# Attention values taken for two rounds at a time, and four rotating PSUM banks in a graph layer

**Profiler page.** The page is one execution under the profiler, slowest core; times in us unless marked ns, Lnnn a source line. Parts: engine busy times, 40 slices in busy tenths (PEclk is TensorE's granted clock), DMA queues, the critical chain, the costliest instruction groups (busy, mean ns, idle before and its releaser), DMA issues.

```text
span 1727.8 us, 45716 instructions
## 1 busy us (share of the span) xinstructions
PE 1708.7 (99%) x14374; PEld 1378.9 (80%) x14374; DVE 1588.7 (92%) x5814; ACT 1368.2 (79%) x5134; POOL 964.1 (56%) x1518
## 2 busy tenths in 40 slices
PE   9899999999999999999999999999999999999997
PEld 7788888888888888888788888888888888888885
DVE  7999999999999999999999999999999999999997
ACT  7787788778878887788778878887888788778876
POOL 2255556555565555556555655556555556555554
PEclk9999999999999999999999999999999999999999
DMA  6777777777777777777777777777777777777775
GB/s 214 197 218 225 223 228 228 223 209 231 232 220 227 219 227 221 220 222 235 217 226 220 232 222 219 226 228 223 229 221 220 226 224 229 225 214 232 220 211 175
DMA packets 276050, 382.59 MB, mean 221 GB/s; under 512 B 25184, under 2 KB 156512, under 8 KB 275680
## 3 DMA queue, kind: packets, MB, share of 16 engines
q1 hardware_dynamic: 275232, 378.64, 74.1%
q10 hardware_dynamic: 576, 1.05, 0.2%
HBM read 212.86 MB, written 166.72 MB: 220 GB/s over the span
## 4 chain that ended last, share of the span: by engine, by line
PE 50%; DMA 1%; DVE 1%; POOL 0%; issue 0%; SPq 0%; ACT 0%; DVEq 0%; POOLq 0%; ACTq 0%
PE ps_w L511 14%; PE ps_w L512 14%; PE ps_w L514 13%; PE ps_s L578 4%; PE ps_o L602 4%; DMA e_t<-blocks 0%; DMA blocks<-e_b 0%; DVE neg_a L916 0%; PE ps_w L628 0%; DVE ln_stats L890 0%; DVE v_sb L874 0%; POOL two_tmp L463 0%; DVE e_b L972 0%; DVE e_sb L962 0%; PE ps_w L620 0%
## 5 line engine op out<-in xcount | busy, mean ns | idle before, releaser
L749 ACT ACTIVATE e_sb<-neg_a,neg_max 128x128 f32<-128x128 f32 x2048 | 793.3, 391 | 159.1 <-DVE neg_max L916 159.1
L916 DVE CUSTOM_DVE_ANT_0 neg_a<-ps_s,adj_sb 128x128 f32<-128x128 f32 x2048 | 442.6, 287 | 68.6 <-PE ps_s L578 68.4
L511 PE MATMUL ps_w<-xt_hi,w_lo 128*128 128x512 f32 x1020 | 414.0, 406 | 0.0
L512 PE MATMUL ps_w<-xt_lo,w_hi 128*128 128x512 f32 x1020 | 400.2, 392 | 0.0
L749 ACT ACTIVATION_READ_ACCUMULATOR e_sb<-neg_a,neg_max 128x1 f32 x2048 | 387.7, 189 | 0.0
L972 DVE STREAM_TRANSPOSE e_b<-e_sb 128x1024 f32<-128x1024 f32 x254 | 316.3, 1245 | 27.2 <-DVE e_sb L962 0.9
L962 DVE SCALAR_TENSOR_TENSOR e_sb<-e_sb,r_inv 128x1024 f32<-128x1024 f32 x256 | 316.3, 1236 | 8.1 <-DVE r_inv L956 0.5
L389 POOL TENSOR_TENSOR o_lo<-o_sb,o_hi 128x512 fp32r<-128x512 f32 x126 | 163.7, 1299 | 285.1 <-ACT o_sb L688 285.1
L924 DVE TENSOR_REDUCE neg_min<-neg_a 128x16 f32<-128x2048 f32 x128 | 292.6, 2286 | 4.4
L514 PE MATMUL ps_w<-xt_hi,w_hi 128*128 128x512 f32 x1020 | 274.0, 390 | 0.0
L511 PEld LDWEIGHTS ps_w<-xt_hi,w_lo 128*128 128x128 f32 x1020 | 191.1, 187 | 64.7 <-issue 25.4
(11 more groups left out here) (117 smaller groups left out, 2622.9 us busy)
## 6 DMA issues: line engine op xcount, KB each, us to landing
blocks<-e_b SPq DMA_DIRECT2D x1016, 128.0 KB, 2.2
e_t<-blocks SPq DMA_DIRECT2D x126, 1024.0 KB, 7.2
x_sb<-x SPq DMA_DIRECT2D x121, 256.0 KB, 4.8
out<-x_sb SPq DMA_DIRECT2D x121, 256.0 KB, 3.7
xt_raw<-xt SPq DMA_DIRECT2D x120, 256.0 KB, 4.8
adj_sb<-adj SPq DMA_DIRECT2D x32, 256.0 KB, 5.0
v_sb<-wk ACTq DMA_DIRECT2D x4, 256.0 KB, 6.6
neg_a<-xt SPq DMA_DIRECT2D x4, 256.0 KB, 5.9
```

The source lines that it names most:

```text
L511: pe.matmul(out, lhs_lo(c), rhs_hi(c), start=(c == 0), stop=False)
L512: pe.matmul(out, lhs_hi(c), rhs_lo(c), start=False, stop=False)
L749: last = act.activation(e_sb[:, i, h, :], neg_a[:, i, h, :], ACT.Exp, scale=-1.0, bias=neg_max[:, i, h:h + 1], accum_out=sums[:, i, h:h + 1])
L916: last = dve.tensor_tensor_reduce(out=neg_a[:, i, h, :], in0=ps_s[h][:, i * NODES:(i + 1) * NODES], in1=adj_sb[:, g % PAIR, i, :], scale=- ...
```

**Starting point.**

| | before |
|---|---|
| median of 3 runs | 1731.02 us |
| profiled execution: own time | 1729.67 us |
| profiled execution: span | 1727.8 us |
| TensorE matmul (PE) busy | 1708.7 us, 99% |
| TensorE weight load (PEld) busy | 1378.9 us, 80% |
| VectorE (DVE) busy | 1588.7 us, 92% |
| ScalarE (ACT) busy | 1368.2 us, 79% |
| GpSimd (POOL) busy | 964.1 us, 56% |
| q1, the queue of SyncE: share of 16 engines | 74.1% |
| granted TensorE clock, mean | 0.998 |

**Reference program.**

```python
# x (128, 128, 512), adj (128, 128, 128), four weights (512, 512)
q, k, v = split_heads(x @ Wq.T), split_heads(x @ Wk.T), split_heads(x @ Wv.T)
a = einsum('bhnd,bhmd->bhnm', q, k) * 512 ** -0.5 + (adj + adj)[:, None]
a = where(any(a != 0, axis=-1, keepdims=True), a, -inf)
p = softmax(a, axis=-1)
p = where(isnan(p), 0.0, p)
o = einsum('bhnm,bhmd->bhnd', p, v)          # back to (128, 128, 512)
y = x + o @ Wo.T
out = (y - mean(y)) / sqrt(var(y) + 1e-5)    # over the last axis
```

**Change tried.** Values are taken in odd rounds only, for rounds f-3 and f-2, one after the other (the last two rounds still take one each). `e_t` gets two buffers, with one `moved` semaphore each. `ps_o` is gone: its bank is the fourth of `ps_w`, and values results rotate through the four with the products. In an odd round ScalarE makes the two copies of the first values result after the exponentials of graph 0 and those of the second after graph 1; in even rounds it makes none. The slots of `o_hi` and `o_lo` are regrouped (two each for tiles 0 and 1, one each for tiles 2 and 3; before, two for tiles 0 to 2). Saving a round's blocks to DRAM now waits for the read of two rounds before.

```diff
--- before.py
+++ after.py
 GROUPS = GRAPHS // GG
 PHASES = GROUPS * TILES
 PAIR = 2
-BANKS = 3
+BANKS = 4
 BLOCK = 32
 BLOCKS = NODES // BLOCK
 SCALE = float(D) ** -0.5
 INF = float("inf")
 ORDER = "kqvo"
 WEIGHT = {"q": 0, "k": 1, "v": 2, "o": 3}
+
 
 
 
     return GG * g + index + 1
 
 
+def valued(f):
+
+    if f >= LAST - 1:
+        return [f - 2]
+    return [f - 3, f - 2] if f % 2 and f > 2 else []
+
+
 def bank_uses():
 
 
-    uses = [use for f in range(-1, PHASES) for use in slots(f)]
-    return uses + [use for use in slots(PHASES) if use[2] != 1]
+    uses = [use for f in range(-1, PHASES) for use in [("values", p, 0) for p in valued(f)] + slots(f)]
+    return uses + [use for use in slots(PHASES) if use[2] != 1] + [("values", LAST - 1, 0)]
 
 
 USES = bank_uses()
 
 
 def o_slot(g, tile):
-    return tile + TILES * (g % PAIR) if tile < TILES - 1 else tile
+    return tile + 2 * (g % PAIR) if tile < 2 else tile + 2
 
 
 def window_chunk(f):
         neg_a = sb("neg_a", [P, GG, TH, NODES])
         e_sb = sb("e_sb", [P, GG, TH, NODES])
         e_b = sb("e_b", [P, GG * TH * NODES])
-        e_t = sb("e_t", [P, GG * TH * NODES])
+        e_t = sb("e_t", [P, PAIR, GG * TH * NODES])
         y_sb = sb("y_sb", [P, 512])
         o_sb = sb("o_sb", [P, 512])
-        o_hi = sb("o_hi", [P, PAIR * TILES - 1, 512], F32R)
-        o_lo = sb("o_lo", [P, PAIR * TILES - 1, 512], F32R)
+        o_hi = sb("o_hi", [P, TILES + 2, 512], F32R)
+        o_lo = sb("o_lo", [P, TILES + 2, 512], F32R)
         ident = sb("ident", [P, P])
         constants = sb("constants", [P, 5])
         ones, eps, minus_half, one_and_half, minus_one = (constants[:, c:c + 1] for c in range(5))
         blocks = e_b[:, :].rearrange("p (m b r j) -> p m r b j", m=2, b=BLOCKS, r=2 * TH)
         blocks_half = e_b[:, :].rearrange("p (m b c) -> p m b c", m=2, b=BLOCKS)
 
-        t_blocks = e_t[:, :].rearrange("p (a m i h j) -> p a m i h j", a=BLOCKS, m=2, i=2, h=TH)
+        t_blocks = [e_t[:, n].rearrange("p (a m i h j) -> p a m i h j", a=BLOCKS, m=2, i=2, h=TH) for n in range(PAIR)]
 
         t_plain = e_b[:, :].rearrange("p (i h n) -> p i h n", i=GG, h=TH)
 
         ps_w = [bank(f"ps_w{n}") for n in range(BANKS)]
         ps_s = [bank(f"ps_s{h}") for h in range(TH)]
-        ps_o = bank("ps_o")
 
         consts = sem("consts")
         CONSTS = 11
         exp_done = sem("exp_done")
         transposed = sem("transposed")
         saved = [sem(f"saved{half}") for half in range(2)]
-        moved = sem("moved")
+        moved = [sem(f"moved{n}") for n in range(PAIR)]
         turned = sem("turned")
         turned_copied = sem("turned_copied")
         last_turned_copied = sem("last_turned_copied")
         w_stage = {"k": v_sb[:, 1], "q": e_sb[:, :].rearrange("p a b c -> p a (b c)"),
                    "v": v_sb[:, 0], "o": x_sb[:, :, :]}
         xt_stage = {(0, c): neg_a[:, c].rearrange("p a b -> p (a b)") for c in range(CH)}
-        xt_stage |= {(1, c): e_t[:, 512 * c:512 * (c + 1)] for c in range(CH)}
+        xt_stage |= {(1, c): e_t[:, 1, 512 * c:512 * (c + 1)] for c in range(CH)}
 
         def x_row(g, i):
 
         def product_bank(kind, g, index):
             return ps_s[0] if (kind, g, index) == ("o", GROUPS - 1, 1) else ps_w[USE[kind, g, index] % BANKS]
 
+        def values_bank(f):
+            return ps_w[USE["values", f, 0] % BANKS]
+
         def turned_bank(i):
             return ps_s[1 + i % 2]
 
         def last_values_bank(half):
-            return ps_o if half else ps_s[3]
+            return values_bank(LAST - 1) if half else ps_s[3]
 
         block = ctx.enter_context(nc.Block())
 
             def move_last(half):
                 f = LAST - 1
                 sp.wait_ge(saved[half], 16 * BLOCKS * (f + 1))
-                sp.wait_ge(values_done, f)
-                sp.dma_start(e_t[:, :].rearrange("p (a m c) -> p a m c", a=BLOCKS, m=2)[:, :, half],
+                sp.wait_ge(values_done, f - 1)
+                sp.dma_start(e_t[:, f % PAIR].rearrange("p (a m c) -> p a m c", a=BLOCKS, m=2)[:, :, half],
                              blocks_d[f % 2].rearrange("a p m c -> p a m c")[:, :, half]).then_inc(last_moved[half], 16)
 
             def save_blocks(f, half):
 
                 sp.wait_ge(transposed, 2 * f + half + 1)
+                if f > 1:
+                    sp.wait_ge(moved[f % PAIR], 16 * (f // PAIR))
                 for a in (0, 2, 1, 3):
                     rows = slice(BLOCK * a, BLOCK * (a + 1))
                     sp.dma_start(blocks_d[f % 2, a, :, half].rearrange("(b j) c -> j b c", b=BLOCKS),
             def move_blocks(f):
                 for half in range(2):
                     sp.wait_ge(saved[half], 16 * BLOCKS * (f + 1))
-                if f:
-                    sp.wait_ge(values_done, f)
-                else:
+                if f > 1:
+                    sp.wait_ge(values_done, f - 1)
+                elif f:
                     sp.wait_ge(xt_lo_done, CH)
-                sp.dma_start(e_t[:, :].rearrange("p (a c) -> p a c", a=BLOCKS),
-                             blocks_d[f % 2].rearrange("a p m c -> p a (m c)")).then_inc(moved, 16)
+                sp.dma_start(e_t[:, f % PAIR].rearrange("p (a c) -> p a c", a=BLOCKS),
+                             blocks_d[f % 2].rearrange("a p m c -> p a (m c)")).then_inc(moved[f % PAIR], 16)
 
             for c in range(CH):
                 stage_chunk(0, c)
                 if f:
                     add(f - 1, -1)
                 chunk_lo(window_chunk(f))
-                if f > 1:
-                    values_lo(f - 2)
+                for p in valued(f):
+                    values_lo(p)
                 ln(f)
                 chunk_lo(late_chunk(f))
                 for s in range(len(slots(f)) - 1):
 
                 if u >= BANKS:
                     kind, g, index = USES[u - BANKS]
-                    free = {"k": k_copied, "q": q_copied, "v": v_copied, "o": o_copied}[kind]
-                    n = count(kind, g, index)
+                    free = {"k": k_copied, "q": q_copied, "v": v_copied, "o": o_copied, "values": values_copied}[kind]
+                    n = g + 1 if kind == "values" else count(kind, g, index)
                     if kind == "o" and n > LATE_O:
                         free, n = last_added, n - LATE_O
                     pe.wait_ge(free, n)
                     pe.wait_ge(v_copied, GG * (g + 1))
                 if f == LAST and quads[0]:
                     pe.wait_ge(last_lo_done, 1)
-                elif f and f < LAST:
-                    pe.wait_ge(values_copied, f)
+                elif f < LAST:
+                    wait_bank(USE["values", f, 0])
                 if f < LAST - 1:
-                    pe.wait_ge(moved, 16 * (f + 1))
+                    pe.wait_ge(moved[f % PAIR], 16 * (f // PAIR + 1))
                 for i in quads:
                     if f == LAST - 1:
                         pe.wait_ge(last_moved[i // 2], 16)
                             pe.wait_ge(last_turned_copied, 1)
                     for h in range(TH):
                         cols = slice((TH * t + h) * HD, (TH * t + h + 1) * HD)
-                        weights = t_plain[:, i, h, :] if f == LAST else t_blocks[:, :, i // 2, i % 2, h, :]
+                        weights = t_plain[:, i, h, :] if f == LAST else t_blocks[f % PAIR][:, :, i // 2, i % 2, h, :]
                         last = pe.matmul(out[HD * h:HD * (h + 1), i * P:(i + 1) * P],
                                          v_sb[:, g % PAIR, i, cols], weights, start=True, stop=True)
                 last.then_inc(values_done, 1)
                 first_product(kind, index)
             for f in range(LAST):
                 scores(f)
-                if f > 1:
-                    values(f - 2, range(GG), ps_o)
+                for p in valued(f):
+                    values(p, range(GG), values_bank(p))
                 for kind, g, index in slots(f):
                     if g == 0 and kind == "v":
                         first_product(kind, index)
                         weight_product(kind, g, index)
 
             scores(LAST)
-            values(LAST - 2, range(GG), ps_o)
+            values(LAST - 2, range(GG), values_bank(LAST - 2))
             first, second, third, late = ((c,) for c in range(TILES))
             pe.wait_ge(o_lo_done, LAST - 2)
             for index in (0, 2, 3):
             last_input(3)
             turn(0)
             turn(1)
-            values(LAST - 1, range(GG), ps_o)
+            values(LAST - 1, range(GG), values_bank(LAST - 1))
             values(LAST, (0, 1), last_values_bank(0))
             turn(2)
             turn(3)
 
             def values_hi(f):
                 g, t = f // TILES, f % TILES
-                if t == TILES - 1 and g:
+                if t > 1 and g:
                     act.wait_ge(made["o"], GG * g)
                 elif g > 1:
                     act.wait_ge(made["o"], GG * (g - 1))
```

(10 more changed lines are left out.)

**Forecast.** TensorE was taken to bound the kernel. Switches would save at most 0.13 us in each of 62 pairs, 8 us in all; a little over half, 4.7 us, was taken, giving 1726.3 us, range 1720 to 1733.

**After the run.** The kernel needs nearly the same time, 0.35% less.

The changed kernel takes 1723.87 us (median of 8 runs, 1722.9 to 1727.11); the kernel before took 1730.17 us in the 8 runs beside them (1729.11 to 1731.42). The ratio is 0.9965, 95% interval 0.9956 to 0.9974: 6.3 us, or 0.35%, faster. The profiled execution took 1723.88 us, with a span of 1722.0 us against 1727.8.

A forecast was written before the change was run, and what follows sets the result against it.

The forecast's parts named there:

- What bounds the kernel: Whole kernel: TensorE bounds it, hardly waiting; with no matmul added or removed, only switches between matmul kinds and new waits act.
- The size of the saving in a pair: TensorE's switches from scores to projections: 4.11 us against 4.24 per two rounds, at most 0.13 us less; 4.7 us taken overall.
- No new wait on TensorE: Odd rounds: two more ScalarE copies make VectorE wait some 0.35 us, a round grows about 0.8 us, TensorE never waits.
- The buffers of the turned weights: Turned weights feeding the values blocks: held in two buffers, they can only come earlier; no size given.
- The other side: Scores-to-projections switch plus gap between values blocks costs 0.2 us more per pair: 4 us lost, 1735 us; slower's chance 0.14.

**Why the prediction was right, and where it was not.**

**What bounds the kernel.** Said: TensorE, with hardly a wait, so only switches between kinds of matmul and new waits can act. Right. TensorE is 99% busy before and after. The main cause of the 6.3 us is that in every second round TensorE goes from the scores straight to the projections, and in the others takes both blocks of values side by side: two rounds take 26.34 us and not 26.52, some 60 times over. Two runs show that it is this and not the rest of the change. With the fourth rotating bank alone the kernel took 1729.95 us against 1729.59, no gain. With everything of the change but the second values block moved behind the first projection of its round, it took 1744.4 us, and two rounds 26.70: the blocks must stand side by side.

**The size of the saving in a pair.** Said: 0.13 us in a pair of rounds as an upper estimate, of which a little over half was taken (0.076 us, 4.7 us in 62 pairs), since semaphore waits between the values blocks and a dearer step from scores to projections might eat into it. Mis-sized: 0.16 us at the switches, 0.18 in the whole pair, 10.6 us over the 59 pairs between rounds 6 and 124. Of the 0.10 us missing in a pair, half (0.05) is that halving, for which the runs show no ground. Another 0.03 is the sum of the switches, 4.08 us and not 4.11, and 0.02 lies in the products behind them, which the sum did not have. In the sum, the step from scores to projections was put at the 0.20 us of idle loads seen between values and projections; it is 0.12 us (809.63 - 808.53 - 0.98). The seam between two values blocks was put at nothing; they load for 1.69 us against 2 x 0.81, 0.07 us more. So what goes is one dear exit from the 32-column values, 0.20 us, for a seam of 0.07, while the cheap gap behind the scores stays in both rounds. The Trainium skill, "TensorEngine Tiling (Array Packing)", section "Key Properties", says that a change of tiling mode drains TensorE. The trace agrees in that the loads idle at each change of shape, for 0.35 us ahead of the scores, 0.12 behind them and 0.20 behind the values, and for 0.07 at the seam without one.

**No new wait on TensorE.** Said: ScalarE's two more copies in odd rounds make VectorE wait about 0.35 us for the last exponentials, which it has to spare, TensorE never waits for it, and the copies of the second values block end some 4 us before a product needs their bank. For TensorE this is right in the long stretch: none of its waits there names VectorE or a bank, and those copies end 3.0 us early (828.88 against 831.84). But VectorE's wait was another one than said. In the odd round after, the last exponentials end at 832.43 us and VectorE takes them up at 832.80 without idling, since it is late itself:

```profile
829.21 1.06 DVE L968 SCALAR_TENSOR_TENSOR r_inv<-recip,nonzero 128x8 f32<-128x8 f32 x1
...
832.80 0.16 DVE L959 RECIPROCAL recip<-sums 128x8 f32<-128x8 f32 x1
...
832.24 0.19 ACT L761 ACTIVATION_READ_ACCUMULATOR e_sb<-neg_a,neg_max 128x1 f32 x1
```

The first of these takes 0.17 us in the kernel before; here GpSimd's subtraction for the second values block runs beside it. These 0.9 us, which the prediction did not have, came mostly out of VectorE's spare time: its waits for scores fell from 68.4 us in all to 11.6.

In the first rounds the step fails. There a round has only three products, TensorE waits 1.6 us ahead of the scores of rounds 3 to 5 even in the kernel before, and whatever delays VectorE or ScalarE shows at once. This is the wait ahead of the scores of round 3 in the timeline of the kernel before:

```profile
54.96 1.17 PE L578 MATMUL ps_s<-k_sb,q_sb 32*128 32x128 f32 x32 [1.56 <-issue]
```

And this is TensorE's timeline after, with the waits ahead of the scores of rounds 3 and 4 and in between, and a matmul behind them:

```profile
53.84 1.17 PE L590 MATMUL ps_s<-k_sb,q_sb 32*128 32x128 f32 x32 [1.50 <-issue]
...
63.03 0.50 PE L523 MATMUL ps_w<-w_hi,xt_lo 128*128 128x512 f32 x1 [0.45 <-ACT o_sb L700]
...
69.82 2.09 PE L590 MATMUL ps_s<-k_sb,q_sb 32*128 32x128 f32 x32 [3.77 <-issue]
...
71.84 0.80 PE L523 MATMUL ps_w<-xt_hi,w_lo 128*128 128x512 f32 x1
```

The scores of round 4 wait for the copy of their queries, which ScalarE makes behind the last exponentials of round 3. That copy begins at 69.14 us and not at 66.45, 2.69 us later. VectorE is 1.59 us late, because GpSimd's subtractions got in the way of two of its operations (with GpSimd held back in round 2 the time from the scores of round 3 to those of round 4 fell from 15.98 to 14.37 us), and the rest, 1.1 us, is about the two copies of the second values block, 0.58 and 0.60 us. And TensorE's granted clock falls, during the wait of 3.77 us (1.00 from 67 to 68 us, 0.59 from 68 to 69): from 69.8 to 75.2 us it is 0.52, near the 1.2 GHz level of the two (1.2 and 2.4), where the kernel before had 1.00 from 69 to 75 us, and the scores take 2.09 us and not 1.17. By round 6 the changed kernel is 3.2 us behind. With the first group left unpaired the time fell from 1723.87 to 1721.28 us, though only 1.3 us of that lie in the first rounds; the clock fell there too, in round 5.

The changed kernel (first fence) and the kernel before (second), by stretches: us, busy time and instructions of each engine, granted clock, DMA share, GB/s.

```profile
69.80:75.20 5.40, 5.38 (x40) 4.49 (x41) 5.17 (x29) 2.52 (x11) 1.66 (x1) 0.52 0.59 147
```

```profile
69.00:75.00 6.00, 6.00 (x37) 4.82 (x30) 5.97 (x34) 3.97 (x17) 1.97 (x2) 1.00 0.79 210
```

**The buffers of the turned weights.** Said: with two buffers they can only come earlier. This did not take the waits away: in the long stretch TensorE waits 0.48 and 0.66 us for a second block's weights, where the kernel before waited 0.20 and 0.46 for a block's. The second block is taken in the same round as before, and the even round ahead of it is 1.05 us shorter, but that this makes the waits longer is not shown: in single executions they came to 1.14 us with the fourth bank alone, where nothing is paired, and to nothing with the two blocks set apart. What did come with pairing is the wait near the end: an output product of round 125 waits 0.77 us for the low part of the second block, which ScalarE now copies one graph later. In all four kernels that still pair there, round 125 took 15.20 to 15.26 us; in the kernel before and with the fourth bank alone it took 13.26, without such a wait.

**The other side.** The way to a slower kernel was a direct step from scores to projections that costs, with the seam between the values blocks, 0.2 us more in a pair than taken. The step cost 0.08 us less, the seam 0.07 us more, and the sum of the switches came out 0.03 us lower.

In sum: the pairs, taken at 4.7 us, were worth 10.6 in the long stretch; the first rounds and the tail, put at nothing, took back 4.1, and the isolated waits 0.7. That 4.7 us were forecast and 6.3 came is in part luck, since the two errors pull against each other. Of the 2.4 us between the 1726.3 forecast and the 1723.87 measured, 0.9 is that the kernel before ran at 1730.17 us beside it and not at 1731.02.

**What to carry to other kernels.**

On a TensorE that never waits, price each kind of switch by itself from the timeline of the weight loads: here 0.35 us of idle loads ahead of the scores, 0.12 behind them, 0.20 behind the values, 0.36 ahead of a values block that follows products, and 0.07 between two such blocks. Then check the sum against the length of a whole round: setting a block apart added 0.49 us of idle loads and 0.36 us of time. Look for blocks of the same shape that can stand side by side. Price the first and last rounds apart from the steady ones: what the long stretch hides (two copies, a subtraction that holds VectorE up) was paid for in the first rounds, where TensorE waits anyway.

**What the runs showed of the hardware beside this.**

One group makes up VectorE's 50 us of extra busy time. Its small product of two factors takes 171 ns in the mean before and 376 after, with the same shape and count (the costliest groups, before and after):

```profile
L956 DVE SCALAR_TENSOR_TENSOR r_inv<-recip,nonzero 128x8 f32<-128x8 f32 x256 | 43.8, 171 | 12.9 <-issue 0.4 <-DVE nonzero L939 0.3
```

```profile
L968 DVE SCALAR_TENSOR_TENSOR r_inv<-recip,nonzero 128x8 f32<-128x8 f32 x256 | 96.3, 376 | 13.0 <-issue 0.4 <-DVE nonzero L951 0.3
```

In the timeline after, GpSimd's second subtraction of an odd round runs beside it, and both end together, at 803.90 and 803.92 us:

```profile
802.86 1.06 DVE L968 SCALAR_TENSOR_TENSOR r_inv<-recip,nonzero 128x8 f32<-128x8 f32 x1
...
802.61 1.29 POOL L401 TENSOR_TENSOR o_lo<-o_sb,o_hi 128x512 fp32r<-128x512 f32 x1 [1.41 <-ACT o_sb L700]
```

In round 2 the same happened to VectorE's normalisation, 2.26 us and not 1.23, and it went away when GpSimd was made to start later. In the kernel before, GpSimd's two subtractions of that round began at 55.46 us, behind VectorE's normalisation at 55.13, and the loss was theirs: 3.30 us for the two against 2.52 after, while VectorE's took 1.23. The Trainium skill, "SBUF — State Buffer", section "Who interferes with whom", says that a VectorE instruction with two inputs in SBUF contends with a GpSimd instruction that reads SBUF, under an exclusive lock, and that the order of issue decides which of them is blocked; the trace agrees with both. In the long stretch no wait of TensorE shows a cost of it. So a busier VectorE, 95% and not 92%, need not mean more work: part of its busy time is being held up.

The fall of the granted clock in the first rounds is not explained by the length of one wait. In the changed kernel it fell during the wait of 3.77 us. With the two values blocks set apart, TensorE waited 3.75 us at the same place, yet the scores behind the wait took 1.19 us, the clock was 1.00 from 70 to 71 us, and only then it fell (0.50 from 72 to 74). With the first group unpaired the waits ahead of the scores (1.56, 1.60, 1.73 us) were those of the kernel before (1.56, 1.58, 1.72), and the clock fell to 0.53 from 81 to 84.6 us, while before it stayed at 1.00. One thing differs just ahead of that fall, a further wait of 0.27 us for turned weights. Whether it decides the matter stays open. TensorE's timeline with the blocks apart (first) and with the first group unpaired (second):

```profile
70.18 1.19 PE L593 MATMUL ps_s<-k_sb,q_sb 32*128 32x128 f32 x32 [3.75 <-issue]
```

```profile
79.54 1.17 PE L592 MATMUL ps_s<-k_sb,q_sb 32*128 32x128 f32 x32 [1.73 <-issue]
80.98 1.94 PE L616 MATMUL ps_w<-e_t,v_sb 128*32 128x128 f32 x32 [0.27 <-DMA e_t<-blocks]
```
